# Order of TensorE's work in a DLRM kernel: a quarter's picks in one run behind the transposes and layer parts

**Trace summary.** How to read it: one execution, slowest core, us unless ns; L and a number is a source line. 1 busy time by engine, 2 the same in 40 slices (tenths; PEclk the granted TensorE clock), 3 DMA queues, 4 the chain that set the end, 5 groups by cost and what they waited for, 6 DMA issues and landing times.

```text
span 412.9 us, 14002 instructions
## 1 busy us (share of the span) xinstructions
PE 368.3 (89%) x6241; PEld 336.2 (81%) x6241; DVE 228.1 (55%) x311; ACT 178.4 (43%) x512; POOL 271.1 (66%) x288
## 2 busy tenths in 40 slices
PE   0847867886999999999999999999999999988896
PEld 0846766785899989999899989998999989876786
DVE  3856765484736684658556774668466763221220
ACT  2316532344235453546253723454354625653332
POOL 5777777777777777777777777777777777500000
PEclk9995998798999999999999999999999999999669
DMA  7759944332333332432335233333253222100000
GB/s 192 186 138 240 265 106 117 79 85 65 81 89 80 84 80 71 110 86 71 81 90 106 71 81 84 86 82 91 67 104 88 72 53 61 46 3 2 2 2 1
DMA packets 24571, 36.08 MB, mean 87 GB/s; under 512 B 6908, under 2 KB 18300, under 8 KB 24512
## 3 DMA queue, kind: packets, MB, share of 16 engines
q1 hardware_dynamic: 15552, 16.82, 17.7%
q0 software_dynamic: 8960, 18.37, 17.2%
HBM read 35.16 MB, written 0.01 MB: 85 GB/s over the span
## 4 chain that ended last, share of the span: by engine, by line
PE 68%; POOL 19%; issue 6%; ACT 3%; DMA 2%; DVE 1%
POOL rows_in L407 19%; PE pick_ps L446 13%; PE pick_ps L448 12%; PE mlp_ps L511 10%; PE gram_ps L465 8%; PE turn_ps L429 7%; PE mlp_ps L522 7%; PE mlp_ps L507 4%; PE mlp_ps L492 3%; PE mlp_ps L480 3%; ACT pairs_row L565 2%; PE mlp_ps L533 2%; DMA rows_in<-tbl,ids_sb 1%; DMA ids_sb<-ids 1%; ACT vecs L698 1%
## 5 line engine op out<-in xcount | busy, mean ns | idle before, releaser
L407 POOL DMA_INDIRECT rows_in<-tbl,ids_sb x280 | 270.3, 965 | 86.9 <-issue 82.6
L593 DVE TENSOR_TENSOR hots<-id_rows,row_of 125x1024 fp32r<-125x1024 int32 (+1 forms) x149 | 172.6, 1173 | 110.7 <-PE pick_ps L448 106.2
L446 PE MATMUL pick_ps<-hots,tab_hi 125*128 125x256 f32 x570 | 168.6, 325 | 17.8 <-DVE hots L593 17.5
L448 PE MATMUL pick_ps<-hots,tab_lo 125*128 125x256 f32 x570 | 150.3, 292 | 0.0
L446 PEld LDWEIGHTS pick_ps<-hots,tab_hi 125*128 125x128 f32 x570 | 114.3, 201 | 20.8 <-issue 18.7
L448 PEld LDWEIGHTS pick_ps<-hots,tab_lo 125*128 125x128 f32 x570 | 114.7, 201 | 0.9
L698 ACT COPY vecs<-turn_ps 128x128 f32<-128x128 f32 (+3 forms) x154 | 64.3, 510 | 58.6 <-PE turn_ps L429 58.2
L429 PE MATMUL turn_ps<-ident,rows_in 128*128 128x128 f32 x296 | 51.8, 295 | 18.3 <-DMA rows_in<-tbl,ids_sb 13.2
L465 PEld LDWEIGHTS gram_ps<-vecs 128*26 128x26 f32 x4096 | 44.1, 104 | 12.0 <-issue 2.6
L465 PE MATMUL gram_ps<-vecs 128*26 128x26 f32 x4096 | 52.6, 192 | 1.4 <-ACT vecs L711 1.1
L429 PEld LDWEIGHTS turn_ps<-ident,rows_in 128*128 128x128 f32 x296 | 33.4, 146 | 22.1 <-DMA rows_in<-tbl,ids_sb 14.7
(11 more groups left out here) (34 smaller groups left out, 155.2 us busy)
## 6 DMA issues: line engine op xcount, KB each, us to landing
id_rows<-id_columns SPq DMA_DIRECT2D x31, 256.0 KB
rows_in<-tbl,ids_sb POOLq DMA_INDIRECT x280
vecs<-tbl SPq DMA_DIRECT2D x3, 448.0 KB
rows_in<-dense SPq DMA_DIRECT2D x16, 64.0 KB
id_rows<-id_columns SPq DMA_DIRECT2D x6, 128.0 KB
w_pairs<-W_top SPq DMA_DIRECT2D x3, 234.0 KB
w_pairs<-tbl SPq DMA_DIRECT2D x1, 560.0 KB
hidden<-tbl SPq DMA_DIRECT2D x1, 560.0 KB
```

Of the source, the lines that this page charges most:

```text
L407: nc.gpsimd.indirect_dma_start(rows_in[:, k % E_RING, i, :], None, tables[f], bass.IndirectOffsetOnAxis(ap=ids_sb[:, t * F + f:t * F + f + ...
L446: nc.tensor.matmul(out, tab_hi[0:KR, chunk_at[i] + c, :], hots[0:KR, a % HOT_RING, k, :], start=(c == 0), stop=False)
L448: mm = nc.tensor.matmul(out, tab_lo[0:KR, chunk_at[i] + c, :], hots[0:KR, a % HOT_RING, k, :], start=False, stop=(c == chunks[i] - 1))
L593: nc.vector.tensor_tensor(hots[0:KR, a % HOT_RING, 0:w, :], id_rows[0:KR, u % ID_RING, at:at + WIDE].unsqueeze(1).to_broadcast([KR, w, WIDE]),
```

**Timings so far.**

| | before |
|---|---|
| median of 3 runs | 412.88 us |
| the profiled execution's own time | 414.79 us |
| its span in the profile | 412.9 us |
| TensorE matmuls busy | 368.3 us (89%) |
| VectorE busy | 228.1 us (55%) |
| ScalarE busy | 178.4 us (43%) |
| GpSimd busy | 271.1 us (66%) |
| mean granted TensorE clock | 0.954 |

**Task.**

```python
e = jnp.stack([tbl_0[ids[:, 0]], ..., tbl_25[ids[:, 25]]], axis=1)   # (2048, 26, 128)
sd = jnp.einsum('bfd,bd->bf', e, dense)                              # 26 products
ss = jnp.einsum('bfd,bgd->bfg', e, e)
pairs = ss[:, iu, ju]                                                # 325 products, upper triangle
z = jnp.concatenate([dense, sd, pairs], axis=1)
h = jnp.concatenate([z, dense], axis=1)
h = jnp.maximum(h @ W_top1 + b_top1, 0.0)                            # 607 -> 512
h = jnp.maximum(h @ W_top2 + b_top2, 0.0)                            # 512 -> 256
y = h @ W_top3                                                       # 256 -> 1
```

**Change tried.** In the first three quarters of a tile the list becomes: the layer parts (with all turns but the quarter's last), then all picks of the quarter in one run, then its last turn. In the fourth quarter all turns and layer parts come first, then the picks. The pieces, and which quarter they are in, stay as they are.

```diff
         picks = [("pick", t, s) for s in range(steps_after(t, i - 1), steps_after(t, i))]
         turns = [("turn", t + 1, g) for g in range(len(members[t + 1])) if TURN_AFTER[g] == i
                  ] if t + 1 < TILES else []
-        return mixed(picks, mixed(after[t, i], turns))
+        return mixed(after[t, i], turns) + picks if i == BURSTS - 1 else mixed(after[t, i], turns[:-1]) + picks + turns[-1:]
```

**After the run.** Run time went up by 2.8%.

| | before | after |
|---|---|---|
| median | 413.87 us (412.19 to 419.44, 4 runs) | 426.11 us (422.07 to 431.16, 4 runs) |
| ratio | | 1.0278, 95% interval 1.0208 to 1.0347 |
| profiled execution's own time | 414.79 us | 431.16 us |
| span | 412.9 us | 429.4 us |
| TensorE matmuls busy | 368.3 us | 374.9 us |

The kernel became 2.8% slower, some 12 us.

A forecast was written before the change was run, and what follows sets the result against it. The prediction took TensorE to bound the kernel from about 112 to 363 us. Waits for the transpose bank (+11 us) less a start about 3 us earlier gave +8 us: 420.5 us, range 413 to 428.

The forecast's parts named there:

- the other side: Strongest opposing case: ScalarE empties the bank in time, only the earlier start is left, 409 us; faster by over 1%: 0.08.
- TensorE bounds the kernel from about 112 us to the last turn: From about 112 to 363 us TensorE is busy 49.8 of 50 us; a tile needs about 22.2 us, its gathers 20.7.
- Longer runs of picks win nothing and do not starve for one-hot matrices: Picks in each quarter: no gain from longer runs; three one-hot buffers hold 9 to 12 picks, so no cost counted.
- A wait of 0.65 us at turn 1 and 0.35 us at turn 4, 1.0 us a tile, 11 us in all: At two quarter borders per tile, turns wait for ScalarE to empty the bank; about 11 tiles, +11 us.
- the work between the turns: Between turns 0 and 1: about 1.2 us, from 0.66 us of products and about 0.5 us for four transposes.
- A start of the bound stretch 3 us earlier: Before 112 us: later turns 0 and 3 put gather waits behind useful picks, so the bound stretch begins about 3 us earlier.
- The tail behind the last turn stays: After the last turn, from about 363 us: the tail stays as it was, no change counted.

**Why the prediction held in the main, and where it missed.**

The prediction was 420.5 us, range 413 to 428, slower by 8 us; measured were 426.11 us, some 12 us more than before. (Its own terms add up to 420.9 us, and to 409.9 us for the other side, where it wrote 409.) The main cause is the one it named: the change moves turns (the transposes of a group of gathered rows into the one transpose bank) so that two of them stand close together, with only a quarter's products (64 small matmuls) between. Twice in each tile of 128 samples one turn now ends a quarter and the next opens the following one (turns 0 and 1, turns 3 and 4), and TensorE, which has no slack in this stretch, waits for ScalarE to empty the bank. With the turns alone moved the kernel took 425.01 us (ratio 1.022, 1.013 to 1.031); with the picks (lookups by one-hot matrices) alone in one run it stayed at 1.003 times the time before, within its interval of no change. The moved turns cost about 7 of the 12 us, between tile 3 and the last of the 16 tiles; the rest is not settled.

**TensorE bounds the kernel from about 112 us to the last turn.** Right. From tile 3 to tile 12 TensorE was idle 0.5 of 222.0 us before, and these ten tiles grew to 228.0 us, and to 228.1 us in a second profile.

**Longer runs of picks win nothing and do not starve for one-hot matrices.** Right in the ten tiles: with the runs alone they took 222.4 us, and TensorE's only wait there was 0.6 us for a gather.

**A wait of 0.65 us at turn 1 and 0.35 us at turn 4, 1.0 us a tile, 11 us in all.** The mechanism was right, and the distances nearly so. From turn 0 to turn 1 it forecast 1.85 us, and it is 1.80 us in each of the ten tiles; from turn 3 to turn 4 it forecast 1.55 us (1.2 us of work and 0.35 us of wait), and it is 1.45 us. With a second bank turn 1 came 1.2 us behind turn 0 wherever no gather was late. That is the 1.2 us of work that was forecast, and it shows that the one bank holds the turns apart. Too large was what this adds to the time: the ten tiles grew by 6.0 us, 0.6 us a tile and not 1.0. The mis-sized term is the work between the turns. Its 0.66 us for a quarter's products is the fastest that the kernel before shows; its products took 0.66 to 0.96 us, 0.77 us on average, and what they take longer comes off the wait. With 0.77 us the two waits are 0.50 and 0.15 us, 0.65 us a tile, an estimate from these distances. Idle times of over 0.15 us show 4.2 us of the growth (0.5 to 4.7 us). With a layer part put between the turns they fell back to 0.4 us and the ten tiles took 224.7 us, so 3.3 of the 6.0 us came back; of the other 2.7 us, 1.5 us were in slower products, whose reason no run shows, and 1.2 us are not placed.

**A start of the bound stretch 3 us earlier.** This failed. Tile 3 started at 114.4 and 111.1 us in two profiles of the changed kernel, against 110.8 us before. The first of them waited 4.79 us for a gather at one turn that began at 108.05 us, with a granted clock of 0.50 from 108 to 112 us. Turns waited 13.2 us for gathers in the whole execution before and 13.8 and 7.9 us in the two profiles, while the waits for the bank were 4.6 us before and 10.2 and 13.0 us after. With the old order left in the first three tiles the kernel still took 422.78 us.

**The tail behind the last turn stays.** True of its work, but the two tiles ahead of the last one lose time too: in tiles 13 and 14, where the picks run out, the new order took 36.1 us against 34.7 us, and TensorE's idle time rose from 1.7 to 3.3 us. So the order itself costs 6.0 + 1.4 = 7.4 us from tile 3 to the last tile, where the prediction had 11. The remaining 4 to 5 us of the 12 are not settled. They lie ahead of tile 3 and in the last tile with the layers behind it, and the time of that last part goes with the granted clock: the same 454 matmuls took 43.4 us at 0.92 and 52.6 us at 0.71, both with the new order there, 45.5 us at 0.84 in the kernel before, and 50.9 us at 0.77 with the picks alone in runs. No run shows that the order sets this clock. So that the measured time lies within 6 us of the forecast is in part luck: 11 us of wait were too many, the 3 us gained at the start did not come, and some 4 us that came from elsewhere were not in the sum.

Three things show the bank as the cause, each for the stretch from tile 3 to tile 12. The distance from turn to turn is the same in every tile and ends 0.15 us after the last copy out of the bank. It shrinks to 1.2 us with a second bank, although that kernel's time says nothing on the change, as its slower gathers made it 13% slower than the kernel before. And the idle time goes when layer parts stand between the turns, although that order was 1.0227 times the time before in total, as it took 3.7 us more in tiles 13 and 14.

**What to carry to other kernels.**

In a hand-made order, what stands between two users of one buffer matters more than how long the runs of like work are: look across the border of the list too, since the end of one quarter and the start of the next are neighbours. Price a wait by the distance from user to user (here 1.8 us: transposes, copies, signal) less the work between, with the mean time of that work and not the fastest, and look at the stretch where the filler work has run out on its own. When two orders are compared by stretches of their traces, cut at marks between which both do the same work.

**What the runs showed of the hardware.**

Behind transposes TensorE's weight loads for the 64 small matmuls of a quarter's products stood behind some 0.17 us of idle time of the load engine (5.0 us in 30 times between 112 and 340 us), and behind picks they did not. This cost nothing that the starts show: the first product starts 0.20 us after the last transpose, and in the kernel before 0.21 us after the last matmul of a pick. The Trainium skill, "TensorE: Matmul & The Clock Gate", Part 2, says that TensorE pulls weight loads ahead of matmuls in flight where their row groups don't conflict, or where the load goes to the background buffer. Why the loads come later behind transposes is open.

With a small table in SBUF instead of PSUM, so that VectorE's comparison reads two operands from SBUF, the comparison kept its 1.17 us, but GpSimd's indirect gathers went from 965 to 1183 ns on average and the kernel, which also had the new order and a second transpose bank, took 469.88 us against 414.43 us before. Gathers that began while a comparison ran took 1510 ns on average (114 of them), against 944 ns with the table in PSUM. In that kernel's timelines one gather took 1.77 us, first GpSimd's rows:

```profile
223.32 0.95 POOL L407 DMA_INDIRECT rows_in<-tbl,ids_sb  x1 [0.30 <-issue]
224.57 1.77 POOL L407 DMA_INDIRECT rows_in<-tbl,ids_sb  x1 [0.30 <-issue]
```

and VectorE's two comparisons in that time:

```profile
224.30 2.36 DVE L593 TENSOR_TENSOR hots<-id_rows,row_of 125x1024 fp32r<-125x1024 int32 x2 [0.32 <-PE pick_ps L448]
```

The Trainium skill, "SBUF — State Buffer", section "SBUF: two separate sides", says that VectorE and GpSimd share a port pair as an exclusive lock, which a VectorE operation with two SBUF inputs takes against a GpSimd operation that reads SBUF. The longer gathers agree with it, and so does that gathers which met no comparison took 950 ns.
